# One gate by transposes and eight through DRAM, in place of three and six, with a new first stage and a new order of work

## The diff under test

The constant TURNED_GATES falls from 3 to 1: only the shared expert's gate is spread by transposes; the eight routed gates go through DRAM and come back in two loads of four gates each. In the first stage, the folding weights (`weights 1`) are loaded from ScalarE's DMA queue in place of SyncE's; `refold 2` (the bias products of the first attention) is planned only behind the first feed-forward product; GpSimd's clearing of buffers (`zero`) is cut in two, the first half behind the first `ffn_bias`, the second behind `p0_res` of the second sequence; the planner lets TensorE begin at 850 ns in place of 400. The planner also gets a patience for each engine, with which it may take a step with a longer tail that starts a little later, other constants, and a new table of urgencies, so the order of the steps changes everywhere. The table is left out here.

```diff
--- before.py
+++ after.py
@@ -28,7 +28,8 @@
 NE = 8
 EX = NE + 1
 HALF = S // 2
-TURNED_GATES = 3
+TURNED_GATES = 1
+GATES_AT_ONCE = (EX - TURNED_GATES) // 2
 MASK_BLOCK = 64
 NJ = S // MASK_BLOCK
 TOKENS_OF_BLOCK = MASK_BLOCK // NH
@@ -49,10 +50,11 @@
 DRAINED, WEIGHTS = 100, 107
 SCORE, AGAIN = 320, 335
 WARM = 222
-PE_START, QUIET = 400, 15000
+PE_START, QUIET = 850, 15000
 WATCHED, ENOUGH = 3400, 0.42
-LONELY = 463
+LONELY = 616
 BIAS = {"full": 100, "row": 100, "col": 100}
+PATIENCE = {"pe": 0, "act": 0, "dve": 0, "pool": 783, "sp": 1481}
 
 WORK = {"st": 54, "sm": 54, "pv": 854, "ffn_y": 854, "o_y": 854, "m_logits": 60, "m_gu": 854, "m_up": 854, "m_down": 1920,
         "p0_qkv": 640, "p1_qkv": 640, "m_gt": 40, "m_bc": 400, "fold": 500, "refold": 500, "spread": 300, "warm": 213}
@@ -64,7 +66,8 @@
     "refold": (("pe", 640), ("act", 500)),
     "spread": (("pe", 500), ("act", 700)),
     "prep": (("act", 450),),
-    "zero": (("pool", 3700),),
+    "zero 0": (("pool", 1650),),
+    "zero 1": (("pool", 2200),),
     "masks": (("pool", 6600),),
     "load": (("sp", 1600),),
     "weights 0": (("sp", 500),),
@@ -110,7 +113,7 @@
     "m_probs": (("act", 122), ("dve", 650)),
     "m_index": (("dve", 1087),),
     "m_pick": (("dve", 427), ("pool", 1000)),
-    "m_gt": (("pe", 436), ("act", 477), ("sp", 5000)),
+    "m_gt": (("pe", 436), ("act", 477), ("sp", 6000)),
     "m_bc": (("pe", 436), ("act", 480)),
     "m_xe": (("pool", 1272),),
     "m_gu": (("pe", 864), ("act", 453), ("dve", 707)),
@@ -129,98 +132,100 @@
 }
 
 HURRY = {
...
 }
 
 
@@ -236,7 +241,7 @@
 
 def parts_of(key):
 
-    return PARTS[f"{key[0]} {key[1]}" if key[0] in ("uts", "weights") else key[0]]
+    return PARTS[f"{key[0]} {key[1]}" if key[0] in ("uts", "weights", "zero") else key[0]]
 
 
 class Plan:
@@ -341,6 +346,7 @@
         while todo:
             best = None
             rows_from = []
+            choices = {engine: [] for engine in ready}
             for node in ready["pe"]:
                 if MODE.get(node[0][0]) == "row" and not node[1] and queues_next(queues, taken, node):
                     c = node[0][0]
@@ -374,9 +380,12 @@
                             for t in rows_from[1:4]:
                                 if start < t <= start + LONELY and t <= dry:
                                     start = t
-                    rank = (start - hurry, -tail[node])
-                    if best is None or rank < best[0]:
-                        best = rank, node, engine, start
+                    choices[engine].append((start - hurry, -tail[node], node, start))
+                if choices[engine]:
+                    soon = min(c[0] for c in choices[engine]) + PATIENCE[engine]
+                    first, late, node, start = min((c for c in choices[engine] if c[0] <= soon), key=lambda c: (c[1], c[0]))
+                    if best is None or (first, late) < best[0]:
+                        best = (first, late), node, engine, start
             assert best, "the steps wait for each other"
             _, node, engine, start = best
             key, i = node
@@ -486,12 +495,13 @@
     t.step("prep", after=[("weights", 2)])
     t.step("refold", 1, after=[("fold", 0)])
     t.step("spread", 0, after=[("weights", 3)])
-    t.step("refold", 2, after=[("weights", 2)])
+    t.step("refold", 2, after=[("weights", 2), (("ffn_y", 0, 0), "pe")])
     t.step("refold", 3, after=[("refold", 2), ("prep",), ("fold", 0)])
     t.step("spread", 1, after=[("weights", 4), ("p0_hi", 0, 1)])
     for i in range(4, 10):
         t.step("refold", i, after=[("weights", 4), ("p0_hi", 0, 1), ("refold", i - 1)])
-    zero = t.step("zero")
+    t.step("zero", 0, after=[("ffn_bias", 0, 0)])
+    zero = t.step("zero", 1, after=[("zero", 0), ("p0_res", 1)])
     masks = t.step("masks", after=[("weights", 4), ("p0_hi", 0, 1)])
 
 
@@ -606,7 +616,7 @@
                                                       (turned, "pe") if turned else None] + sums[-1:]))
         copied.append(t.step("uts", *own, after=[sums[-1], state] + copied[-1:]))
         if kind == "S1":
-            t.step("divide", b, g, after=[("uts",) + own, zero])
+            t.step("divide", b, g, after=[("uts",) + own, ("zero", 0)])
             state = t.step("state", b, g, after=[("divide", b, g)])
         else:
             t.step("turn", *own, after=[("uts",) + own])
@@ -824,7 +834,7 @@
             def weights(n, i):
 
 
-                for dst, source in loads[i] if i in (1, 3, 4) else ():
+                for dst, source in loads[i] if i in (3, 4) else ():
                     sp.dma_start(dst, source).then_inc(loaded[i], 16)
 
             def load(n, b):
@@ -840,7 +850,7 @@
                 if n:
                     sp.wait_ge(sem["m_xe"], EX * n)
                 for c in range(2):
-                    cols = slice(c * 3 * S, (c + 1) * 3 * S)
+                    cols = slice(c * GATES_AT_ONCE * S, (c + 1) * GATES_AT_ONCE * S)
                     sp.dma_start(G[:, TURNED_GATES * S:][:, cols],
                                  gates_dram[n % 2][cols].partition_broadcast(P)).then_inc(gates_in[c], 16)
 
@@ -1141,7 +1151,7 @@
 
         @block.scalar
         def _(act):
-            for i in (0, 2):
+            for i in (0, 1, 2):
                 for dst, source in loads[i]:
                     act.dma_start(dst, source).then_inc(loaded[i], 16)
 
@@ -1478,6 +1488,7 @@
 
                 if n == 0:
                     dve.wait_ge(*read(("spread", 1)))
+                    dve.wait_ge(sem["zeroed_rest"], ZEROED_REST)
                 if tc == 0:
                     dve.wait_ge(sem["p1_r"], b + 1)
                     if b:
@@ -1504,7 +1515,7 @@
             def divide(n, b, g):
 
                 if n == 0:
-                    dve.wait_ge(sem["zeroed_rest"], ZEROED_REST)
+                    dve.wait_ge(sem["zeroed_rest"], 3)
                 dve.wait_ge(sem["ut_copied"], window_no("S1", b, g) + 1)
                 link(nc.vector.reciprocal(rden[:], s1t[:, :, HD]))
                 link(nc.vector.tensor_tensor(st8[:], s1t[:, :, 0:HD], rden[:].unsqueeze(2).to_broadcast([P, TC * NG, HD]),
@@ -1655,13 +1666,14 @@
                 ins.then_inc(sem["pool_step"], 1)
                 pool.wait_ge(sem["pool_step"], steps[0])
 
-            def zero(n):
-
-                rest = [qstack[:], shift[0][:], shift[1][:], v_tok[:], v_sb[1][0][:], v_sb[1][1][:]]
-                for t in rest:
+            def zero(n, i):
+
+                some = ([qstack[:], shift[0][:], shift[1][:]], [v_tok[:], v_sb[1][0][:], v_sb[1][1][:]])[i]
+                for t in some:
                     nc.gpsimd.memset(t, 0.0).then_inc(sem["zeroed_rest"], 1)
-                pool.wait_ge(sem["zeroed_rest"], len(rest))
-                nc.gpsimd.memset(v_tok[:, :, :, HD:HD + 1], 1.0).then_inc(sem["zeroed_rest"], 1)
+                if i == 1:
+                    pool.wait_ge(sem["zeroed_rest"], ZEROED_REST - 1)
+                    nc.gpsimd.memset(v_tok[:, :, :, HD:HD + 1], 1.0).then_inc(sem["zeroed_rest"], 1)
 
             def masks(n):
 
@@ -1783,8 +1795,8 @@
                     pool.wait_ge(*read(("m_xt", b, k)))
                 if e < TURNED_GATES:
                     pool.wait_ge(*read(("m_bc", b, k, e)))
-                elif e % 3 == 0:
-                    pool.wait_ge(gates_in[e // 3 - 1], 16 * (run + 1))
+                elif (e - TURNED_GATES) % GATES_AT_ONCE == 0:
+                    pool.wait_ge(gates_in[(e - TURNED_GATES) // GATES_AT_ONCE], 16 * (run + 1))
                 if n >= 2:
                     pool.wait_ge(*filled(up_of[n - 2]))
                 nc.gpsimd.tensor_tensor(xe[n % 2][:], xT_m[run % 2][:], G[:, e * S:(e + 1) * S],
```

More of the change, by code:

```diff
@@ L131 @@
 HURRY = {
[L132 to L158, removed]
@@ L159 @@
-    ('o_t', 0, 1): -5300, ('o_t', 1, 0): -23500, ('o_t', 1, 1): 17800, ('o_t',): -3100, ('o_y', 1, 1): 11800,
[47 rows of a table removed]
-    ('state', 0, 2): -11900, ('state', 0, 3): 19300, ('state', 1, 1): -54000, ('state', 1, 2): -1300,
-    ('state', 1, 3): 31000, ('state',): -18100, ('store',): -7000, ('tu', 'L1', 0): -42200,
[5 rows of a table removed]
-    ('turn', 'S2', 1, 1): -30300, ('turn', 'S2', 1, 2): -55000, ('turn', 'S2', 1, 3): 6900, ('turn',): -3200,
[7 rows of a table removed]
-    ('uts', 'S2', 1): -36400, ('uts', 'S2', 1, 0): -1600, ('uts', 'S2', 1, 3): 15500, ('uts',): 12100,
@@ L223 @@
-    ('we', 2): -1700, ('we', 3): -1100, ('we', 4): -85800, ('weights',): 18300, ('ze',): -2800,
+    ('di', 0, 0): -1500, ('di', 0, 2): -16700, ('di', 0, 3): 200, ('di', 1, 1): -2800, ('di', 1, 3): 100,
+    ('divide', 0, 0): 5700, ('divide', 0, 1): 2700, ('divide', 0, 2): 100, ('divide', 0, 3): 38100,
+    ('divide', 1, 0): 800, ('divide', 1, 1): 200, ('divide', 1, 2): -22600, ('divide', 1, 3): 13000,
+    ('divide',): 21400, ('ff', 0, 0): -2500, ('ff', 0, 1): 2500, ('ff', 1, 0): -21100,
+    ('ffn_aggr', 1, 0): -10800, ('ffn_aggr',): 26800, ('ffn_bias', 0, 0): -6600, ('ffn_bias', 0, 1): -4800,
```

(28 more changed lines are left out.)

## What the kernel has to compute

```python
x = x + 0.5 * _L0_ffn_ref(_layernorm(x), ...)      # folded into one 128x128 product
x = x + _L0_attn_ref(_layernorm(x), ...)           # 16 heads of 8; softmax attention applied twice ("S1", "S2")
x = x + 0.5 * _L0_ffn_ref(_layernorm(x), ...)
x = x + 0.5 * _L1_ffn_ref(_layernorm(x), ...)      # mixture of experts
x = x + _L1_attn_ref(_layernorm(x), ...)           # masked attention ("L1")
x = x + 0.5 * _L1_ffn_ref(_layernorm(x), ...)      # the same experts again
...
def _L1_ffn_ref(x, gate_w, w1, w2, w3, w1s, w2s, w3s):
    scores = jax.nn.softmax(xt @ gate_w.T, axis=1)
    top_scores, sel = jax.lax.top_k(scores, 2)     # each token takes two of 8 experts
    ...
    for e in range(8):
        h = silu(xe @ w1[e]) * (xe @ w3[e])        # xe: tokens scaled by their gate, zero where not chosen
        out_routed = out_routed + h @ w2[e]
    hs = silu(xt @ w1s[0]) * (xt @ w3s[0])         # the shared expert sees every token
    out = hs @ w2s[0]
```

## Where the time went without the edit

| what | before |
|---|---|
| median of 3 runs | 414.3 us (414.02 to 414.31) |
| the profiled execution, its own time | 414.11 us |
| its span on the slowest core | 412.3 us (cores 409.8 to 412.3) |
| TensorE busy | 398.6 us, 97% |
| VectorE busy | 312.1 us, 76% |
| ScalarE busy | 280.4 us, 68% |
| GpSimd busy | 104.1 us, 25% |
| chain that ended last | TensorE 69%, VectorE 16%, DMA 5%, GpSimd 3%, ScalarE 3% |
| of it: loads of G from DRAM | 4% |
| granted TensorE clock, all cores | 1.0 |

### One profiled run, no edit

How to read it: one execution, slowest core, us unless ns; L and a number is a source line. 1 busy time by engine, 2 the same in 40 slices (tenths; PEclk the granted TensorE clock), 3 DMA queues, 4 the chain that set the end, 5 groups by cost and what they waited for, 6 DMA issues and landing times.

```text
span 412.3 us, 7090 instructions; the slowest of 8 cores (409.8 to 412.3 us)
## 1 busy us (share of the span) xinstructions
PE 398.6 (97%) x2544; PEld 203.9 (49%) x2544; DVE 312.1 (76%) x723; ACT 280.4 (68%) x558; POOL 104.1 (25%) x137
## 2 busy tenths in 40 slices
PE   8889999999999999999999999999999999999996
PEld 7674334434343443338553553385545534348546
DVE  3481899898788876897948999849898999354571
ACT  2349999899999989443498755307988777952220
POOL 8556520000000133330400234404000322224440
PEclk9999999999999999999999999999999999999999
DMA  6400000000000000500010004000100040000500
GB/s 134 159 1 2 1 2 0 2 1 2 2 0 2 0 2 2 154 0 2 5 25 1 2 2 154 0 2 9 22 2 1 2 150 6 2 0 3 178 0 27
DMA packets 9587, 10.91 MB, mean 26 GB/s; under 512 B 5529, under 2 KB 8249, under 8 KB 9426
## 3 DMA queue, kind: packets, MB, share of 16 engines
q1 hardware_dynamic: 9266, 10.14, 8.5%
q10 hardware_dynamic: 288, 0.33, 0.4%
HBM read 9.30 MB, written 0.57 MB: 24 GB/s over the span
## 4 chain that ended last, share of the span: by engine, by line
PE 69%; DVE 16%; DMA 5%; POOL 3%; ACT 3%; issue 2%; DVEq 0%; ACTq 0%; POOLq 0%
PE ps L1042 17%; PE ps L1114 12%; PE ps L1024 10%; PE ps L893 9%; PE ps L1133 7%; PE ps L1062 7%; DVE shift L1540 5%; DMA G<-gates_dram 4%; PE ps L887 3%; PE ps L900 2%; ACT probs L1239 1%; POOL xe L1790 1%; DVE qk L1421 1%; DMA gates_dram<-gT 1%; PE ps L950 1%
## 5 line engine op out<-in xcount | busy, mean ns | idle before, releaser
L1239 ACT ACTIVATE probs<-ps 128x512 f32<-128x512 f32 x384 | 203.8, 629 | 47.2 <-PE ps L1024 46.0
L1540 DVE TENSOR_REDUCE shift<-ps 128x1 f32<-128x512 f32 x256 | 161.6, 681 | 17.8 <-PE ps L1062 15.1
L1042 PE MATMUL ps<-probs,v 128*32 128x512 f32 x768 | 101.2, 604 | 1.2 <-ACT probs L1239 0.7
L1024 PE MATMUL ps<-qT,kT 32*128 32x512 f32 x384 | 92.6, 490 | 0.0
L1062 PE MATMUL ps<-kT,qT 32*128 32x512 f32 x256 | 73.7, 490 | 0.1
L1114 PE MATMUL ps<-xe,w_sb 128*128 128x512 f32 x144 | 68.4, 607 | 2.0 <-POOL xe L1790 1.8
L1024 PEld LDWEIGHTS ps<-qT,kT 32*128 32x128 f32 x384 | 38.3, 181 | 55.6 <-ACT probs L1239 30.7
L1790 POOL TENSOR_TENSOR xe<-xT_m,G 128x512 f32<-128x512 f32 x36 | 45.7, 1272 | 66.2 <-PE ps L1114 40.3
L1062 PEld LDWEIGHTS ps<-kT,qT 32*128 32x128 f32 x256 | 29.6, 181 | 39.2 <-issue 13.8
L1314 ACT ACTIVATE hid<-ps 128x512 f32<-128x512 f32 x36 | 21.7, 602 | 32.1 <-PE ps L1114 32.1
L1114 PEld LDWEIGHTS ps<-xe,w_sb 128*128 128x128 f32 x144 | 24.5, 189 | 32.6 <-issue 18.1
(11 more groups left out here) (173 smaller groups left out, 385.6 us busy)
## 6 DMA issues: line engine op xcount, KB each, us to landing
G<-gates_dram SPq DMA_DIRECT2D x8, 768.0 KB, 6.7
w_sb<-in_w SPq DMA_DIRECT2D x1, 1152.0 KB, 8.6
w_sb<-in_w SPq DMA_DIRECT2D x1, 576.0 KB, 9.7
v<-v_tok SPq DMA_DIRECT2D x32, 18.0 KB, 1.9
X<-in_x SPq DMA_DIRECT2D x2, 256.0 KB, 4.5
out<-X SPq DMA_DIRECT2D x2, 256.0 KB, 4.4
wqkv<-in_wqkv ACTq DMA_DIRECT2D x1, 192.0 KB, 5.0
wqkv<-in_wqkv SPq DMA_DIRECT2D x1, 192.0 KB, 4.4
```

The source lines that it names most:

```text
L1024: nc.tensor.matmul(bank, kT[b][rows, g * S + kc * P:g * S + (kc + 1) * P], qT[b][rows, g * S:(g + 1) * S], start=True, stop=True).then_inc ...
L1042: ins = nc.tensor.matmul(bank[ROWS * j:ROWS * (j + 1), :], v[:, at:at + ROWS], probs[:, n % QUADS, j, :], start=(kc == 0), stop=(kc == TC ...
L1239: nc.scalar.activation(probs[:, quad % QUADS, lane[key], :], side_bank(key), ACT.Exp).then_inc(sem["exp_done"], 1)
L1540: nc.vector.tensor_reduce(negative[:, tc, at:at + 1], side_bank(key), AX_X, ALU.max, negate=True).then_inc(sem["sm_read"], 1)
```

## Measured

New time over old: 1.0128, so slower.

| what | before | after |
|---|---|---|
| median | 414.3 us | 419.54 us (419.39 to 419.74, 4 runs) |
| ratio | 1 | 1.0128, 95% interval 1.0113 to 1.0143 |
| span of the profiled execution, slowest core | 412.3 us | 417.7 us (cores 414.5 to 417.7) |
| TensorE busy | 398.6 us | 403.1 us |
| ScalarE busy | 280.4 us | 277.1 us |

The kernel became slower by 1.3%, though eight spreads of a gate (four transposes and a copy each) are gone and the first stage is shorter. A few executions of the experiments ran longer at a lower granted clock, and the ratios leave them out where the medians do not, so the ratio is the number to go by.

A forecast was written before the change was run, and what follows sets the result against it. The prediction took TensorE to bound the middle (busy in 97% of the span) and latency chains the two ends. Its terms, -2.2 - 2.9 + 2.2 = -2.9 us, gave 411.4 us, between 407.5 and 415.5.

The forecast's parts named there:

- The first stage: Start of the kernel: fewer warming products, bias products behind the feed-forward, no early GpSimd clearing; at most 2.6 us saved, 2.2 counted.
- The transposes that go: Two spread gates fewer in each of four runs: 4.2 us of TensorE, of which 2.9 us counts by its 69% share.
- the load that starts sooner: Last run: the first load through DRAM was predicted to start 1.0 us sooner.
- the likeliest case: Whole kernel: the sum -2.2 - 2.9 + 2.2 = -2.9 us, giving 411.4 us; faster was given 0.69.
- The strongest way to the other side: Nothing fills the waits: 4.5 us in the last run, about as much in the second; 418 us; slower was given 0.21.
- The longer trip: Last run: the first load, from issue to first use, grows by bytes from 6.0 to 8.0 us.
- The experts behind the trip of the last run: Last run: eight experts instead of six stand behind the first load, 1.77 us each, 3.5 us more.
- the filling: Last run, 4.5 us longer behind its routing: products of the run before can fill the wait; half counted, 2.2 us.

The follow-up runs named there:

- run 1024: No label of a run: the words are "in the last run 1024 KB", the load's size in the changed kernel, in use 6.03 us after issue on core 3.

## Review

### Why the prediction was wrong

The forecast was 411.4 us, 2.9 faster; measured are 419.54, 5.2 slower. The main cause lies in the second of the four runs of the experts. The gates of a run leave for DRAM and come back spread over the partitions, and during this trip TensorE used to make the products of the two routed experts whose gates were spread by transposes. With one gate spread so, these two wait for the trip's end. On one core, against a kernel with the same new first stage and three gates, 4.1 us of experts' products in the trip became 0.8, and the time from the gates' leaving to the sum over the experts grew from 20.5 to 25.6 us. These 5.1 us are most of the 6.4 by which the last sum is late there. With one gate alone, the old first stage and an order fitted on its own, the same stretch grew by 5.4 us (20.5 to 25.9), and the kernel was slower by 1.15% (0.5 to 1.8) too.

Point by point:

- **The first stage, counted as -2.2 us: right in sum, not in all parts.** The new first stage alone, with three gates, ran at 0.9947 (0.9911 to 0.9983) of the time before, 2.2 us less with an interval from 0.7 to 3.7. Fewer warming products gave 0.4 us where 0.8 was counted (the token transposes begin at 7.19 in place of 7.60 us), and the bias products put behind the feed-forward the rest of the 2.05 us by which VectorE reaches the first residual, X, sooner (13.06 to 11.01, slowest cores). No row shows a share of GpSimd's clearing there: X waits for TensorE in both kernels. At the first score product 2.0 us are left on core 4 (29.48 to 27.41).
- **The transposes that go, counted as -2.9 us by TensorE's share of the chain: this step failed.** In the last run they stood ahead of the gates' leaving, and there 1.3 us came back (2.6 us from GpSimd's product that ends the routing to the gates' leaving became 1.3); the forecast had 1.0 of that already, in the load that starts sooner. In the whole the time that they freed was not used: 26.9 us of warming products became 34.7, and TensorE's busy time rose from 398.6 to 403.1 us. An average share of the chain was put on work that stood in stretches with limits of their own.
- **The second run was left out of the likeliest case: this step decided the sign.** The sum counted a single run, the last, and put the second at nothing; it costs 5.1 us. Attention of one sequence alone is left to fill its trip, and there the chain that ended last goes through VectorE's row maxima (1.80, 0.68 and 1.89 us of it between 244.4 and 254.4 us on the slowest core). Behind the trip the stretch grew from 13.3 to 18.4 us, 3.4 of it two experts and the rest the later start behind attention and warming. The strongest way to the other side had named this run, with 418 us for the whole. That this lies near 419.5 is partly luck: it had the last run lose 4.5 us too, and the transposes paid in full.
- **The longer trip, counted as 2.0 us more for the last run by bytes: wrong in size.** From issue to first use it took 6.03 us with 1024 KB and 6.03 with 768 on the slowest cores, and 6.41 with 512 on the core that was slowest after the change.
- **The experts behind the trip of the last run, counted as two more of 1.77 us: the filling was foreseen, the sum met by luck.** Not two but three experts moved behind the trip (15.64 us of products in place of 10.59). On one core the stretch from the gates' leaving to the sum grew by 5.0 us, where 4.5 were counted before any filling, but for another reason: it holds as many experts' products as before (15.64 and 15.66 us), and 8.2 in place of 3.2 us of the third run's sum, which now fills the trip. That sum is missing ahead of the leaving, beside the routing, where TensorE now warms for 2.1 us in place of 0.5 and idles for 1.8. That the planner would fill the trip with the run before had been forecast; from the second run's sum to the last the kernel loses 1.2 us net, with about 2 us of transposes gone in that time.
- **The sum on one core**, against the kernel with the new first stage and three gates: 1.1 us late when the first run's gates leave, 1.6 more by its sum, 2.6 won back before the second run's gates leave, 5.1 lost in the second run, 1.2 from there to the last sum: 6.4, and the spans are 408.8 and 415.3 us.

The bytes of the loads aren't the main cause: with half of them in each load and the same order the kernel took 1.0093 (1.0057 to 1.013) of the time before in place of 1.0128, about a quarter of the loss, with an interval that reaches from nothing to a little over half; the loads themselves came no sooner, and the median spans of the two dies stayed the same. What part of the 1.1 us at the start of the first run the order has stays open, as does what the new table and the planner's patience do with three gates, and whether another order could fill the second trip.

### What to carry to other kernels

Before work is moved behind a round trip, ask what the busiest engine does during the trip: work that needs no answer from it can be worth its whole duration there, and taking away "overhead" that feeds it can lose more than the overhead. Count this for each stage that has such a trip, not only for the last, and don't weigh removed work by an engine's share of the whole chain. Where other work is drawn into the trip, look for the gap that it leaves at its old place before the stretch with the trip is called longer. If warming products grow in the trace after, the engine had less to do when it could have worked, however high its busy share is.

### What the runs showed of the hardware

The broadcast loads from DRAM did not follow their bytes: in the last run 1024 KB were in use 6.03 us after the issue on core 3, and 512 KB, in the kernel with half the bytes, 6.41 us after on the same core; on core 4 of the changed kernel 1024 KB were in use after 4.35 us (380.27 to 384.62).

A VectorE product of two small SBUF operands was held up by GpSimd. In the last run of the changed kernel the normalization of the gates (128x32) took 1.07 us and ended with GpSimd's product; the same instruction took 0.19 us in the second run, where GpSimd stood still (timelines of core 4):

```profile
373.57 1.27 POOL L1802 TENSOR_TENSOR xe<-xT_m,G 128x512 f32<-128x512 f32 x1 [0.84 <-PE ps L1124]
...
373.82 1.07 DVE L1600 TENSOR_TENSOR pr<-el,lmax 128x32 f32<-128x32 f32 x1
```

```profile
241.01 0.19 DVE L1600 TENSOR_TENSOR pr<-el,lmax 128x32 f32<-128x32 f32 x1
```

In the third run it took 0.57 us and ended at 331.37, GpSimd's product at 331.32. In the last run it stands on the way from the routing to the gates, which the third run's experts that were put there lengthened by 0.9 us. That belongs to this order and not to the gates: with one gate alone and another order the instruction took 0.19 us in the last run. The Trainium skill, "SBUF — State Buffer", section "SBUF: two separate sides", says that VectorE with two SBUF inputs and a GpSimd instruction that reads SBUF share a port pair as an exclusive lock, and that the later one waits for the whole instruction; by that rule the product would end with GpSimd's, and the trace agrees (374.89 and 374.84 us).
